# A routed layer on 8 cores: empty places of the expert list are left out of the row gathers

### Which function is being tuned?

```python
x = x + delta_net(layernorm(x))       # 16 heads of 64, a scan over 2048 tokens
h = layernorm(x)                      # below: the routed layer
top_vals, top_idx = top_k(h @ Wg.T + bg, 2)          # 16 experts, 2 for each token
cw = one_hot(top_idx) weighted by softmax(top_vals)
gu = h @ Wgu[e] + bgu[e]                             # 1024 -> 2 x 1024
gate, up = min(gu[::2], 7), clip(gu[1::2], -7, 7)
out_e = ((up + 1) * gate * sigmoid(1.702 * gate)) @ Wd[e] + bd[e]
x = x + sum over the token's two experts of cw * out_e
```

### What was edited?

The list is filled with the row number 4096 (`NOROW`), and no longer with 0, so places without a token keep that number. The row gathers get a bound of 2047 and pass over rows beyond it. What is added for the last 5 token tiles becomes the number less 4096, since it is summed onto the fill. The first 8 tiles, whose buffers have nothing in them yet, get their numbers cut to at most 2047, so that they fetch row 2047 in empty places; the other 40 tiles keep what the buffer held from 8 tiles before.

```diff
+NOROW = 4096
...
-            sp.wait_ge(s_cst, 4)
+            sp.wait_ge(s_cst, 5)
             sp.dma_start(out=tab_d.rearrange("(p k) c -> p (k c)", p=128), in_=u_sb).then_inc(d_tab, 16)
...
-            gp.memset(u_sb, 0.0).then_inc(s_cst, 1)
+            blank = u_sb.rearrange("p (k c) -> p k c", c=2)
+            gp.memset(blank[:, :, 0], float(NOROW)).then_inc(s_cst, 1)
+            gp.memset(blank[:, :, 1], 0.0).then_inc(s_cst, 1)
...
+            last_row = gp.to_reg(T - 1)
...
                 gp.indirect_dma_start(
                     out=hblk[n % NHB], out_offset=None, in_=hs_d,
-                    in_offset=IndirectOffsetOnAxis(ap=ids_i[:, tile:tile + 1], axis=0)
-                ).then_inc(d_h[n % NHB], 16)
+                    in_offset=IndirectOffsetOnAxis(ap=ids_i[:, tile:tile + 1], axis=0),
+                    bounds_check=last_row, oob_is_err=False).then_inc(d_h[n % NHB], 16)
...
-            gp.wait_ge(s_ids, 1)
+            gp.wait_ge(s_ids, 2)
...
-                ve.tensor_scalar(out=mark[2 * k], in0=tbn, scalar1=spt[:, 4 + k:5 + k], scalar2=128.0 * (NT - NSP + k // 2),
+                ve.tensor_scalar(out=mark[2 * k], in0=tbn, scalar1=spt[:, 4 + k:5 + k], scalar2=128.0 * (NT - NSP + k // 2) - NOROW,
...
-            ve.tensor_copy(ids_i, psum[BP0][:, 0:NTL])._wait_ge(s_sel, 1).then_inc(s_ids, 1)
+            assert sorted(order[:NHB]) == list(range(NHB))
+            ve.tensor_scalar(out=ids_i[:, 0:NHB], in0=psum[BP0][:, 0:NHB], scalar1=float(T - 1), scalar2=None,
+                             op0=ALU.min)._wait_ge(s_sel, 1).then_inc(s_ids, 1)
+            ve.tensor_copy(ids_i[:, NHB:NTL], psum[BP0][:, NHB:NTL]).then_inc(s_ids, 1)
```

### What does the profiler show before the change?

One profiled execution on the slowest core, in us unless ns is written; L12 is line 12 of the kernel. 1 busy time (PEld: TensorE's weight loads), 2 busy tenths in 40 slices (PEclk: granted clock), 3 DMA queues, 4 the chain that ended last, 5 costly groups with the idle time before them and its releaser, 6 DMA issues.

```text
span 1521.8 us, 46721 instructions; the slowest of 8 cores (1496.7 to 1521.8 us)
## 1 busy us (share of the span) xinstructions
PE 1156.2 (76%) x19656; PEld 871.7 (57%) x19656; DVE 821.9 (54%) x2064; ACT 507.8 (33%) x1219; POOL 296.4 (19%) x311
## 2 busy tenths in 40 slices
PE   2697858888788888763499888778788879889910
PEld 1474646666566666541377667567576657667700
DVE  2466646667666666646355454434454445354528
ACT  1253434445444444431133232222232223233300
POOL 2000011111111111100423322222322222321145
PEclk9899989999999999865699999888999989899955
DMA  9718122122121111761668999999999999995378
GB/s 173 166 14 131 53 47 47 48 48 48 48 48 34 34 34 34 133 134 36 118 140 150 181 176 169 179 168 179 180 169 177 176 174 174 180 171 112 104 268 326
DMA packets 71258, 189.43 MB, mean 124 GB/s; under 512 B 42368, under 2 KB 42880, under 8 KB 64400
## 3 DMA queue, kind: packets, MB, share of 16 engines
q0 software_dynamic: 29664, 130.20, 49.9%
q1 hardware_dynamic: 41392, 56.24, 12.0%
HBM read 684.13 MB, written 33.70 MB: 472 GB/s over the span
## 4 chain that ended last, share of the span: by engine, by line
PE 40%; DMA 28%; DVE 13%; issue 9%; ACT 5%; POOL 3%; another core or an unknown queue 2%; POOLq 0%; ACTq 0%; DVEq 0%; SPq 0%
DMA sb_gu<-wgu,wpi_i 9%; DMA sa_gu<-wgu,wpi_i 8%; DMA sc_gu<-wgu,wpi_i 7%; PE pb L878 7%; PE pb L880 7%; PE pb L899 5%; PE pb L694 5%; PE pb L702 3%; DMA wq_sb<-wq 3%; DVE tt L965 2%; PE pb L601 2%; DVE vch L1007 2%; PE pb L579 2%; PE pb L737 1%
## 5 line engine op out<-in xcount | busy, mean ns | idle before, releaser
L1312 DVE TENSOR_SCALAR g<-pb,bias_f 128x128 bf16<-128x128 f32 x384 | 107.7, 343 | 290.9 <-PE pb L878 276.7
L1492 ACT ACTIVATE u<-pb,bias_f 128x128 bf16<-128x128 f32 x384 | 109.8, 369 | 405.3 <-PE pb L880 391.3
L878 PE MATMUL pb<-hxT,sa_gu 128*128 128x128 bf16 x1152 | 153.1, 235 | 43.0 <-DMA sa_gu<-wgu,wpi_i 42.2
L880 PE MATMUL pb<-hxT,sa_gu 128*128 128x128 bf16 x1152 | 152.9, 235 | 4.6 <-issue 4.6
L878 PEld LDWEIGHTS pb<-hxT,sa_gu 128*128 128x128 bf16 x1152 | 122.6, 107 | 47.9 <-issue 46.9
L965 DVE TENSOR_TENSOR tt<-pb,tt 128x512 bf16<-128x512 f32 x160 | 109.7, 686 | 73.5 <-PE pb L601 66.5
L878 PE MATMUL pb<-hxT,sb_gu 128*128 128x128 bf16 x960 | 120.5, 228 | 35.7 <-DMA sb_gu<-wgu,wpi_i 35.0
L468 POOL TENSOR_TENSOR tt<-mt,idrep 128x512 bf16<-128x512 bf16 x32 | 36.8, 1149 | 532.2 <-DVE mt L1023 532.2
L1381 ACT ACTIVATE mm<-pb 128x512 bf16<-128x512 f32 x160 | 95.1, 594 | 133.7 <-PE pb L579 132.6
L878 PE MATMUL pb<-hxT,sc_gu 128*128 128x128 bf16 x960 | 117.2, 225 | 24.7 <-DMA sc_gu<-wgu,wpi_i 23.6
L880 PEld LDWEIGHTS pb<-hxT,sa_gu 128*128 128x128 bf16 x1152 | 122.5, 106 | 6.7 <-issue 5.7
(11 more groups left out here) (219 smaller groups left out, 2336.1 us busy)
## 6 DMA issues: line engine op xcount, KB each, us to landing
oed<-outst SPq DMA_DIRECT2D x48, 256.0 KB
x<-x SPq DMA_DIRECT2D x16, 512.0 KB, 5.6
xsp<-x SPq DMA_DIRECT2D x16, 512.0 KB
sb_gu<-wgu POOLq DMA_DIRECT2D x2, 2048.0 KB
hs<-h2b SPq DMA_DIRECT2D x16, 256.0 KB, 2.2
sa_gu<-wgu POOLq DMA_DIRECT2D x2, 2048.0 KB
sb_gu<-xsp SPq DMA_DIRECT2D x8, 512.0 KB
out<-sb_gu SPq DMA_DIRECT2D x8, 512.0 KB
```

What stands on the lines that cost most here:

```text
L878: mg = pe.matmul(psum[2 * g][:, f * EW:(f + 1) * EW], gu_w[st_][:, w0:w0 + 128], rhs, start=first, stop=last)
L880: mu = pe.matmul(psum[2 * g + 1][:, f * EW:(f + 1) * EW], gu_w[st_][:, 4096 + w0:4096 + w0 + 128], rhs, start=first, stop=last)
L1312: ve.tensor_scalar(out=g1[g][:, f * EW:(f + 1) * EW], in0=psum[2 * g][:, f * EW:(f + 1) * EW], scalar1=bias_f[n % 2][:, 4 * g + f:4 * g + ...
L1492: ac.activation(out=u1[g][:, f * EW:(f + 1) * EW], in_=psum[2 * g + 1][:, f * EW:(f + 1) * EW], func=AF.Identity, bias=bias_f[n % 2][:, 8 ...
```

### What were the times without the change?

| what | before |
|---|---|
| time, median of 3 runs | 1519.93 us (1519.55 to 1529.74) |
| the profiled execution: its time / its span | 1523.41 us / 1521.8 us |
| spans of the 8 cores | 1496.7 to 1521.8 us |
| PE busy, mean granted clock (core 5, the slowest) | 1156.2 us, 0.887 |
| DVE / ACT / POOL busy | 821.9 / 507.8 / 296.4 us |
| software queue: share of 16 engines' span | 49.9%, 130.20 MB |
| hardware queue: share of 16 engines' span | 12.0%, 56.24 MB |

### What did the forecast say?

The prediction took the saturated DMA engines to set the expert stage's pace: 10 us saved on rows less 1 us added gave 9 us, all on the path, so 1511 us, with a range of 1497 to 1521 us.

### Did it help?

New time over old: 0.9708, so faster.

| | before | changed |
|---|---|---|
| median, 6 runs each on the same chip | 1526.99 us (1519.55 to 1538.47) | 1486.88 us (1477.60 to 1517.95) |
| profiled execution: its time / its span | 1523.41 / 1521.8 us | 1480.93 / 1479.4 us |
| spans of the 8 cores | 1496.7 to 1521.8 us | 1449.2 to 1479.4 us |
| software queue | 130.20 MB | 126.50 MB |

The ratio, after to before, is 0.9708 with a 95% interval of 0.964 to 0.9776: the change makes the kernel 2.9% faster, some 44 us, where 9 were forecast.

What follows compares the result with a forecast made beforehand.

Steps and rivals of the forecast that it cites:

- What bounds the stage: Expert stage, 900 to 1300 us: DMA engines always busy (share 1.01, 174 to 175 GB/s); PE waits 89 us for weights.
- The number of rows: Row gathers after the first 8 tiles: of 2048 empty places, about 1700 rows, 3.5 MB, are no longer fetched.
- rows gathered after 1370 us: End of the expert stage: rows gathered after about 1370 us gain nothing, as the DMA share is 0.34; few are.
- The price of a row: Row gathers, priced by the last stage's 357 GB/s at full share: 3.5 MB are about 10 us of all 16 engines.
- the 20 us called an upper bound: Row gathers: the 3.5 MB priced at the saturated stretch's own 175 GB/s, most of which is cast weights.
- The cost of what is added: A second memset of some 0.5 us ahead of the weight loads and one tiny DVE operation; 1 us subtracted.
- The strongest way to the other side: Row gathers: out-of-bounds places cost nearly a row's time, or the fullest engine sets the same end; about 1521 us.
- Faster by over 1%: Whole kernel: the outcome class of a gain above 1%, given a chance of 0.25.

### Why was the prediction wrong: too small by a factor of five?

**The cause of the outcome.** The kernel became 2.9% faster, some 44 us, because the 1812 places without a token had all fetched one and the same row, in the stage where the DMA engines are saturated. Places of one gather that ask for one row together, nearly all 128 of them in every third tile, hold the DMA engines for much longer than as many different rows. With the same places fetching rows of their own, so the same bytes and packets, the kernel took 0.9782 of the time before (0.9722 to 0.9842); with row 0 put back it took 1.0012 of it. Of the 44 us some 36 are therefore the sharing of the row (0.0230 x 1550 us between these two runs on one chip, 25 to 46 by their intervals, 20 ns a row). The rest, some 10 us or 6 ns a row, is the plain price of the bytes. The times alone do not show it surely (0.0074 x 1520 = 11 us over two chips, with an interval that takes in 0), but the packet records do: from the kernel with row 0 put back to the one with rows of their own the packets of the row gathers fall from 63.8 to 40.0 us of all 16 engines, and from there to the changed kernel to 30.1 us, 9.9 less. (By these records alone the sharing holds the engines for 24 us, under the 36 by the times but near their lower bound; what the other 12 are stays open.) With every place of 40 tiles on row 0 the kernel became 4.05% slower, 63 us for 3308 more sharers or 19 ns each, which is the same price found by adding instead of taking away.

**What bounds the stage: right.** The prediction said that the DMA engines set the pace, that TensorE's idle time there is waiting for weights, and that what is taken from the engines comes back as time. From 900 to 1300 us their share stayed at 1.01 to 1.02 while the rate rose from 174 to 182 GB/s and above, and the waits for gate and up weights fell from 88.9 to 48.8 us.

**The number of rows: right enough.** 1700 rows or 3.5 MB were forecast, 1812 rows or 3.71 MB left the queues. The forecast also set aside rows gathered after 1370 us, by a share of 0.34 that its window shows only from 1400 us on; it made no difference, as the last row gather was issued at 1342.8 us.

**The price of a row: the step that failed.** "The price of a row is taken from the last stage, which moves rows of the same kind" gave 10 us. The rows are alike in size and in queue, but the last stage fetches different rows and the empty places one and the same. As the price of different rows the figure was good: 6 ns were forecast, and between the kernel with rows of their own and the one that fetches no rows from the ninth tile on, on one chip, a row was worth 6 ns (3 to 8 by the intervals). What was missing is the term on top, some 36 us. For the same reason the 20 us called an upper bound were none: they went by the mean rate of the stretch, which assumes that each byte takes its engine about the same time. The trace of before had a sign of the other thing that was not looked at: in slices of 10 us its rate fell to 143, 146 and 151 GB/s with the engines busy all the while, against a lowest of 165 after, and in just these slices most packets of the row gathers took over 300 ns, against a median of 159.

**The cost of what is added: right.** 1 us was allowed; the memsets grew by 0.23 us and the cast by 0.15 us, and the run with row 0 put back, which keeps both, is at 1.0012 of the time before.

**The strongest way to the other side, that a place out of bounds costs its engine nearly a row's time or that one engine stays full: it did not come.** A place out of bounds still leaves a packet, 902 of them under 512 B for 1812 rows, but such a packet took 9 ns. With all rows of 40 tiles left out in this way the kernel took 0.9597 of the time before, so the saving was not eaten by one engine that stayed full either. The trace of before could have settled the price: its weight gathers leave out places in the same way, and the packets of 4 bytes in its queue took 9 ns each.

**The range** (1497 to 1521 us) had no room for a row that costs four times the usual price. "Faster by over 1%" had a chance of a quarter, when its one big unknown, what a shared row costs, could only move the time down.

### What carries over to other kernels?

Look at what padding fetches. If the unused places of a gather all name the same row, they are not cheap repeats but the dearest rows of the gather: here 24 ns each against 6 in a saturated stage. Leave them out by a bound, or, where the buffer must get some data, spread them: with nine rows for 128 places three quarters of the gain were there with no byte less. The changed kernel itself still names one row, 2047, in the 2048 - 1812 = 236 empty places of its first 8 tiles, and one of these gathers had packets of 475 ns on average; to spread them is the next thing to try, and no run did. And a price taken from another stage needs the same pattern of addresses, beside the same size and queue.

### What did the runs show of the hardware?

A source row shared by many places of one gather makes the packets that fetch it long: two rows took 208 ns on average with different rows, 219 with nine for a tile, 331 with the empty places (1812 of 5120, most of them in tiles that are nearly all empty) on row 0, and 608 with every place of 40 tiles on it. Packets of weights beside them stayed at 1555 to 1613 ns. At an unchanged busy share of 1.01 to 1.02 and with the same bytes in all, the 16 engines together wrote 182 to 187 GB/s with different rows or with nine for a tile, 174 to 178 with the empty places of a tile on one row, 157 with all 128 places on one. The profile's busy share of the DMA engines does not tell this from more work; the rate beside it does, but only between kernels that write the same bytes: with no rows from the ninth tile on it was 175 to 177 GB/s in the fastest kernel. Where the loss arises, at the memory or on the way to it, no run here shows; nor where between some 16 sharers and a nearly empty tile's 106 to 128 the price begins; nor whether a core that runs alone would pay it, as all 8 ran at once.

The Trainium skill tells of a loss of a similar kind in the page "DMA: Bandwidth & Descriptors", section "Latency and other measured facts": plain copies whose partitions lie at a pitch of 4 MiB moved 103 GB/s against 207 at 512 KiB, which it puts down, as an inference, to streams that fall on one memory channel together. No run here varied a pitch; what this case adds is the pitch of zero, where the loss shows too, and where nine rows for a tile, each beside the next, are enough to be rid of it. Whether the two losses have one cause is not shown.

TensorE's granted clock moved with its waits. From 900 to 1300 us it was 0.86 of 2.4 GHz with all places on row 0, where TensorE was busy 74 to 76 of 100 us; 0.90 to 0.92 before (busy 79 to 84); and 0.93 to 0.95 after (busy 84 to 91). TensorE's work was the same, so the clock follows from the waits here. One gate or up product on the first weight buffer took 235 ns on average before and 230 ns after; how much of the gain that is, no run separates.
